# Graph network on one core: all gathered rows by Pool's indirect DMA, none by SyncE and ScalarE

### Which function is being tuned?

```python
def mean_agg(h):                        # inv_deg: 1 / max(in-degree, 1)
    return segment_sum(h[src], dst, num_segments=N) * inv_deg
def conv(h, W_msg, W_edge, W_root, b):
    msg = h[src] @ W_msg + edge_attr @ W_edge
    agg = segment_max(msg, dst, num_segments=N)
    agg = where(isneginf(agg), 0.0, agg)
    return agg + h @ W_root + b
h = maximum(layernorm(x), 0.0)
n1 = mean_agg(h)                        # round 0
n2 = mean_agg(n1)                       # round 1
x = x + 0.5 * n1 + 0.5 * n2
h = maximum(layernorm(x), 0.0)
c1 = leaky_relu(conv(h, W1_msg, W1_edge, W1_root, b1))   # round 2
c2 = leaky_relu(conv(c1, W2_msg, W2_edge, W2_root, b2))  # round 3
return x + c2
```

### Which lines change?

The plan of side groups and all that served it go: the tile `side`, its semaphores, the loops of SyncE and ScalarE that read its rows, and the choice between `side` and `rows` on TensorE. Pool gathers all 1,564 columns in each round, each into its ring slot; the ring slots' semaphores are now one set for each round, counted from zero. In round 0 the node ids beside the gathered rows (`rows[..., D + 1]`) are written by ScalarE, from a copy of its own for each group, and no longer by VectorE. In the nodes' part after round 1 ScalarE copies the windows of chunk k + 1 in step k, where it copied those of chunk k + 2; after the other rounds it stays at k + 2. `start_b` has a tile of its own.

```diff
@@ -44,13 +44,9 @@
 UNIT = 4
 HOTS = 4
 SCANS = 4
-PLAN = {r: {0: (9, 2), 1: (9, 3)} for r in (0, 1)} | {r: {0: (9, 0), 1: (15, 4)} for r in (2, 3)}
 SWEEPS = -(-GROUPS // RING)
 LAST = GROUPS - (SWEEPS - 1) * RING
 W = GRP * P
-TURNS = 14 * RING
-SIDES = {r: {e: (SWEEPS - 1) // span for e, (span, _) in PLAN[r].items()} for r in PLAN}
-ASIDE = {r: {(b + 1) * PLAN[r][e][0] * RING + PLAN[r][e][1]: (e, b) for e in PLAN[r] for b in range(SIDES[r][e])} for r in PLAN}
 TILES = -(-N // P)
 LEFT = N - (TILES - 1) * P
 CHUNK = 7
...
@@ -254,49 +247,17 @@
         def chunk(buffer, q):
             return buffer[:, bass.ds(q * (CHUNK * D), CHUNK * D)].rearrange("p (t d) -> p t d", t=CHUNK)
 
-        def came(r, slot):
-
-            return 16 * sum(min(COLS - g * GRP, GRP) for k in range(r) for g in range(slot, GROUPS, RING) if g not in ASIDE[k])
-
-        def sweeps(engine, r, body):
-
-            marked = sorted({g // RING for g in ASIDE[r]})
-
-            def passed(i):
-
-                return {seat: sum(g // RING < i and g % RING == seat for g in ASIDE[r]) for _, seat in PLAN[r].values()}
-
-            body(0, RING, passed(0), {})
-            next_to = 1
-            for at in marked + [SWEEPS - 1]:
-                if next_to < at:
-                    with engine.Fori(next_to, at) as i:
-                        body(i, RING, passed(at), {})
-                if at >= next_to:
-                    body(at, RING if at < SWEEPS - 1 else LAST, passed(at), {g % RING: ASIDE[r][g] for g in ASIDE[r] if g // RING == at})
-                next_to = at + 1
-
-        def side_rows(engine, r, e, b, p):
-
-            span, seat = PLAN[r][e]
-            at = bass.ds(b * (span * RING * GRP) + (span * RING + seat) * GRP, GRP)
-            for k, row in enumerate(numbers(engine.engine, src_sb[p:p + 1, at], N - 1)):
-                engine.dma_start(side[p:p + 1, e, k, 0:D], tables[r][bass.ds(row, 1), :]).then_inc(side_in[r, e][k % 2], 16)
-
-        def side_sums(engine, r, e):
-
-            for s in range(2):
-                engine.wait_ge(tstored[r][s], 16 * (CHUNKS // 2))
-            span, seat = PLAN[r][e]
-            with engine.Fori(0, SIDES[r][e]) as b:
-                engine.wait_ge(picked[r], b * (span * RING) + (seat + 1))
-                for p in range(P):
-                    side_rows(engine, r, e, b, p)
-
-        def numbers(engine, ap, most=NPAD):
+        def sweeps(engine, body):
+
+            body(0, RING)
+            with engine.Fori(1, SWEEPS - 1) as i:
+                body(i, RING)
+            body(SWEEPS - 1, LAST)
+
+        def numbers(engine, ap):
 
             return nc.values_load_multi_w_load_instructions(
-                ap, engines=[engine], min_val=0, max_val=most,
+                ap, engines=[engine], min_val=0, max_val=NPAD,
                 skip_runtime_bounds_check_because="ranks are below the count of nodes")[1]
 
         block = ctx.enter_context(nc.Block())
...
@@ -354,28 +315,18 @@
                 sp.wait_ge(root_sb[r - 1], CHUNKS)
                 for u in range(2):
                     unit(0, u, UNIT)
-                span, seat = PLAN[r][0]
-                units = 2 * span
-                with sp.Fori(0, SIDES[r][0]) as b:
-                    sp.wait_ge(rows_ps[r], b * (span * RING) + (seat + 1))
-                    for t in range(units):
-                        unit(b * span + (1 + t // 2), t % 2, UNIT)
-                        for p in range(t * P // units, (t + 1) * P // units):
-                            side_rows(sp, r, 0, b, p)
-                with sp.Fori(SIDES[r][0] * span + 1, SWEEPS - 1) as i:
+                with sp.Fori(1, SWEEPS - 1) as i:
                     for u in range(2):
                         unit(i, u, UNIT)
                 unit(SWEEPS - 1, 0, UNIT)
                 unit(SWEEPS - 1, 1, LAST - UNIT)
 
-            side_sums(sp, 0, 0)
             store_table(0)
 
             sp.dma_start(row_cur, cur_r).then_inc(s_row, 16)
             sp.dma_start(row_prev, prev_r).then_inc(s_row, 16)
             sp.wait_ge(flag_row, 3)
             sp.dma_start(flags.rearrange("(p k) -> p k", p=P), row_flag).then_inc(s_flags, 16)
-            side_sums(sp, 1, 0)
             store_table(1)
             sp.wait_ge(s_flags, 16)
             load_units(2)
...
@@ -418,15 +369,13 @@
                     pool.wait_ge(tstored[r][s], 16 * (CHUNKS // 2))
                 used = picked[r] if r in sums else rows_ps[r]
                 for g in range(GROUPS):
-                    if g in ASIDE[r]:
-                        continue
                     if g >= RING:
-                        pool.wait_ge(used, (g - RING if g - RING not in ASIDE[r] else g - 2 * RING) + 1)
+                        pool.wait_ge(used, g - RING + 1)
                     for j in range(GRP):
                         c = g * GRP + j
                         pool.indirect_dma_start(rows[:, g % RING, j, 0:D], None, tables[r][:, :],
                                                 bass.IndirectOffsetOnAxis(src_sb[:, c:c + 1], 0)
-                                                ).then_inc(landed[g % RING], 16)
+                                                ).then_inc(landed[r][g % RING], 16)
 
                 pool.wait_ge(folded[r], COLS)
 
...
@@ -480,6 +429,14 @@
                     norm(0, q - 1, (q - 1) % 2)
             for r in range(ROUNDS):
 
+                def stage_ids(i, n):
+                    for j in range(n):
+                        g = i * RING + j
+                        if after(i, 1):
+                            act.wait_ge(picked[0], g - (RING - 1))
+                        act.copy(rows[:, j, :, D + 1], node1[:, bass.ds(i * (RING * GRP) + j * GRP, GRP)]
+                                 ).then_inc(ids_ready, 1)
+
                 def copy_running(g, slot):
 
                     act.wait_ge(runT_ps[r], g + 1)
...
@@ -497,7 +454,7 @@
                         act.copy(comp[0:D, bass.ds(at, P)], ps[0:D, WIN + slot % 2 * BANK + j * P:WIN + slot % 2 * BANK + (j + 1) * P]
                                  ).then_inc(folded[r], 1)
 
-                def extract(i, n, b, upto):
+                def extract(i, n):
 
                     for j in range(n):
                         g = i * RING + j
...
@@ -505,10 +462,6 @@
                             copy_running(g - 1, j - 1)
                         if after(g, 2):
                             windows(g - 2, j - 2)
-                        if b is not None:
-                            t = upto + j
-                            for p in range(min(t * P // TURNS, P), min((t + 1) * P // TURNS, P)):
-                                side_rows(act, r, 1, b, p)
 
                 if r:
                     act.wait_ge(win_sb[r - 1], CHUNKS)
...
@@ -519,25 +472,18 @@
                     act.wait_ge(const, 12)
                     act.wait_ge(prep, PREP_ALL)
                 act.copy(ids, iota_b[:, :]).then_inc(ids_placed, 1)
-                if r in sums:
-                    act.wait_ge(s_src, 16)
-                    side_sums(act, r, 1)
-                else:
-                    extract(0, RING, None, 0)
-                    span, seat = PLAN[r][1]
-                    with act.Fori(0, SIDES[r][1]) as b:
-                        act.wait_ge(rows_ps[r], b * (span * RING) + (seat + 1))
-                        for t in range(span):
-                            extract(b * span + (1 + t), RING, b, t * RING)
-                    with act.Fori(SIDES[r][1] * span + 1, SWEEPS - 1) as i:
-                        extract(i, RING, None, 0)
-                    extract(SWEEPS - 1, LAST, None, 0)
+                if r == 0:
+                    sweeps(act, stage_ids)
+                elif r in maxima:
+                    sweeps(act, extract)
                     copy_running(GROUPS - 1, LAST - 1)
                     windows(GROUPS - 2, LAST - 2)
                     windows(GROUPS - 1, LAST - 1)
 
                 if r == 0:
                     act.wait_ge(count_steps, 4)
+
+                ahead = 1 if r == 1 else 2
 
                 def starts_of(k):
 
...
@@ -566,7 +512,8 @@
                         first = starts_of(0)
                         act.wait_ge(folded[r], COLS)
                         windows_of(0, 0, first)
-                        windows_of(1, 1, starts_of(1))
+                        if ahead == 2:
+                            windows_of(1, 1, starts_of(1))
                     if has(k, 0):
                         act.wait_ge(win_ps[r], k + 1)
                         if after(k, 2):
...
@@ -592,8 +539,8 @@
                     if not known(k) or k + 1 < CHUNKS:
                         if r:
                             stage_rel(k + 1, 1 - s)
-                    if not known(k) or k + 2 < CHUNKS:
-                        windows_of(k + 2, s, starts_of(k + 2))
+                    if not known(k) or k + ahead < CHUNKS:
+                        windows_of(k + ahead, (s + ahead) % 2, starts_of(k + ahead))
```

(63 more changed lines are left out.)

### Where does the old version spend its time?

The page is one execution under the profiler, slowest core; times in us unless marked ns, Lnnn a source line. Parts: engine busy times, 40 slices in busy tenths (PEclk is TensorE's granted clock), DMA queues, the critical chain, the costliest instruction groups (busy, mean ns, idle before and its releaser), DMA issues.

```text
span 8187.5 us, 163518 instructions
## 1 busy us (share of the span) xinstructions
PE 5181.3 (63%) x25651; PEld 3826.7 (47%) x25651; DVE 3317.3 (41%) x7071; ACT 1435.2 (18%) x4686; POOL 5982.7 (73%) x6395
## 2 busy tenths in 40 slices
PE   3444444445344444444687878787798788878787
PEld 2333333334333333333565556565575565655555
DVE  5444444445433333333433333333343333334335
ACT  1000000001000000000432323232242232323233
POOL 6777777776777777777677777677667777777776
PEclk6555555556555555555687887788887787888888
DMA  3111111112111111111244434343324443434343
GB/s 92 41 41 41 42 41 41 41 41 57 45 41 42 41 42 41 41 42 40 51 92 92 93 91 97 84 98 91 84 69 95 92 92 90 95 88 100 90 98 76
DMA packets 342636, 555.10 MB, mean 68 GB/s; under 512 B 218024, under 2 KB 218024, under 8 KB 316968
## 3 DMA queue, kind: packets, MB, share of 16 engines
q0 software_dynamic: 195584, 300.81, 16.8%
q1 hardware_dynamic: 129284, 243.47, 11.9%
q10 hardware_dynamic: 16932, 3.35, 0.3%
HBM read 522.27 MB, written 24.87 MB: 67 GB/s over the span
## 4 chain that ended last, share of the span: by engine, by line
POOL 39%; issue 19%; PE 15%; ACTq 14%; ACT 6%; SPq 3%; DMA 2%; DVE 1%; DVEq 0%; POOLq 0%
POOL rows L427 39%; ACTq L284 8%; ACTq L298 5%; ACT comp L497 4%; PE ps L682 4%; PE ps L660 4%; PE ps L658 4%; SPq L284 2%; DMA rows<-table,src_sb 1%; PE ps L671 1%; SPq L298 1%; ACT arena L488 1%; ACTq L497 1%; PE ps L744 1%; PE ps L639 1%
## 5 line engine op out<-in xcount | busy, mean ns | idle before, releaser
L427 POOL DMA_INDIRECT rows<-table,src_sb x6112 | 5787.4, 947 | 2055.7 <-issue 1836.6
L639 PE MATMUL ps<-arena,rows 128*98 128x128 f32 (+1 forms) x6096 | 1521.4, 430 | 2120.6 <-DMA rows<-table,src_sb 1384.2
L639 PEld LDWEIGHTS ps<-arena,rows 128*98 128x98 f32 (+1 forms) x6096 | 1266.4, 277 | 2398.2 <-DVE comp L866 2008.7
L881 DVE TENSOR_TENSOR_SCAN arena<-arena,ps 96x512 f32<-96x512 f32 x782 | 997.6, 1276 | 2509.9 <-PE ps L660 2479.7
L866 DVE TENSOR_TENSOR comp<-comp,ps 98x128 f32 (+1 forms) x3128 | 894.9, 286 | 2184.4 <-PE ps L639 1869.3
L682 PE MATMUL ps<-arena 128*96 128x128 f32 x6256 | 1022.3, 317 | 422.4 <-ACT arena L488 419.2
L658 PE MATMUL ps<-arena,we 32*96 32x512 f32 x1564 | 1020.7, 737 | 325.8 <-DMA side<-table 207.8
L660 PEld LDWEIGHTS ps<-ident,rows 128*96 128x96 f32 x6128 | 823.3, 188 | 728.5 <-issue 728.5
L682 PEld LDWEIGHTS ps<-arena 128*96 128x96 f32 x6256 | 880.7, 196 | 481.5 <-issue 421.7
L849 DVE TENSOR_TENSOR arena<-ps,meta 128x512 f32<-128x512 f32 x1564 | 1050.6, 672 | 29.6 <-issue 25.9
L660 PE MATMUL ps<-ident,rows 128*96 128x128 f32 x6128 | 1011.9, 317 | 0.0
(11 more groups left out here) (91 smaller groups left out, 1074.7 us busy)
## 6 DMA issues: line engine op xcount, KB each, us to landing
side<-table SPq DMA_DIRECT2D x10240, 0.4 KB
arena<-flags SPq DMA_DIRECT2D x194, 768.0 KB
side<-table ACTq DMA_DIRECT2D x8192, 0.4 KB
rows<-table,src_sb POOLq DMA_INDIRECT x6112
arena<-in_eat SPq DMA_DIRECT2D x194, 256.0 KB
table<-arena SPq DMA_DIRECT2D x56, 336.0 KB, 2.8
out<-xs SPq DMA_DIRECT2D x13, 336.0 KB
xs<-in_x SPq DMA_DIRECT2D x6, 672.0 KB, 6.0
```

The source lines that it names most:

```text
L427: pool.indirect_dma_start(rows[:, g % RING, j, 0:D], None, tables[r][:, :], bass.IndirectOffsetOnAxis(src_sb[:, c:c + 1], 0)).then_inc(lan ...
L639: m = pe.matmul(ps[0:w, at + k * P:at + (k + 1) * P], got[:, k, 0:w], hot[:, j % HOTS, k, :], start=True, stop=True)
L881: dve.tensor_tensor_scan(run[:, slot % SCANS], fe[0:D, slot // UNIT, q * W:(q + 1) * W], ps[0:D, ROWS + slot % 2 * BANK:ROWS + slot % 2 * ...
```

### How long did it take before?

| | before |
|---|---|
| measured, median of 3 | 8177.62 us (8175.39 to 8180.76) |
| the profiled execution | 8189.3 us, span 8187.5 us |
| POOL busy | 5982.7 us (73%), of it L427 5787.4 us |
| PE busy | 5181.3 us (63%) |
| DVE busy | 3317.3 us (41%) |
| ACT busy | 1435.2 us (18%) |
| first gather of rounds 1, 2, 3 starts | 2043.6, 4071.2, 6153.3 us |
| last gather of rounds 2, 3 ends | 6035.8, 8116.4 us |
| 400 to 1600 us (round 0): PE busy, granted clock | 591 us, 0.51 |
| 4300 to 5900 us (round 2): PE busy, granted clock | 1302 us, 0.81 |

### What happened to the run time?

Change in run time: +0.81%.

| | before | after |
|---|---|---|
| median, lowest to highest of 8 runs each | 8180.81 us (8175.39 to 8197.90) | 8249.60 us (8246.96 to 8251.08) |
| profiled span | 8187.5 us | 8249.5 us |
| gathers of rounds 0, 1, 2, 3, first start to last end | 1911.6, 1907.5, 1969.6, 1963.0 us | 1956.2, 1954.3, 1952.2, 1952.2 us |
| stretches without gathers: 0 to 1, 1 to 2, 2 to 3, after the last | 72.2, 120.1, 112.5, 71.2 us | 71.2, 117.8, 111.9, 73.5 us |

The ratio after to before is 1.0081 (95% interval 1.0070 to 1.0092): slower by 69 us. By the two profiles the kernel lost 44.7 and 46.8 us in the gathers of rounds 0 and 1 and gained 17.4 and 10.8 us in those of rounds 2 and 3. The last gather of round 2 before ended at 6040.8 us; the 6035.8 us of the table ahead of the prediction is the end of an earlier one.

The account below looks back on a forecast made before the run. The prediction took Pool's gathers to bound rounds 0 and 1, and the side reads on ScalarE and SyncE to bound rounds 2 and 3 until near each round's end; 100 - 18 + 3 = +85 us gave 8263 us, range 8243 to 8290.

Parts of the forecast that it names:

- +100 for rounds 0 and 1: Rounds 0 and 1: 40 columns more each on the Pool's path at 1.251 us, +50 us a round, +100 together.
- -18 for rounds 2 and 3: Rounds 2 and 3: without side reads Pool sets the pace, 1,956 us against 1,965, -9 us a round, -18 for both.
- +3 for a small part: After round 1: ScalarE copies windows one chunk ahead instead of two, same work per chunk, +3 us allowed.
- The other way out, a faster Pool without side reads: Rival, all rounds: side reads slow Pool's issue; column falls to 1.235 us, 100 us less, about 8160 us; no chance stated.
- the price given for rounds 2 and 3 keeping their pace: Alternative for rounds 2 and 3: they keep 5.05 us a group, time nearer 8300 us; no chance stated.
- the register loads and issues of the side reads on ScalarE and SyncE: Rounds 2 and 3: these, with ScalarE's window copies, were said to be the bound, Pool at 2% of the chain.
- Pool's pace without side reads: Rounds 2 and 3: Pool expected to gather 1,564 columns at 1.251 us each, in 1,956 us, with TensorE following.
- the node ids on ScalarE: Round 0: node ids move from VectorE to ScalarE, idle there; expected to change nothing.

### Why was the prediction right in its direction and a little high?

The kernel became slower by 69 us, 8249.6 us against 8180.8 us; the forecast was 85 us and 8263 us, as +100 for rounds 0 and 1, -18 for rounds 2 and 3 and +3 for a small part. The main cause: Pool, whose gathers follow one another without a wait in rounds 0 and 1, got 80 more columns there, at 1.25 us each. On one chip the gathers of round 0 grew from 1907.8 to 1957.4 us and those of round 1 from 1903.7 to 1954.4 us when all side groups went, 100.3 us together, in one profiled execution of each. With the side groups of rounds 0 and 1 kept and those of rounds 2 and 3 given to Pool, the kernel was faster than before by 22 us (ratio 0.9971); with all of them given to it the ratio was 1.0089, and the step between the two, for the 80 columns alone, is some 97 us. So rounds 0 and 1 carry the loss, and rounds 2 and 3 give part of it back.

*Rounds 0 and 1, +100 us.* The prediction took 80 columns times 1.251 us, since Pool was idle there only by its own issue time. That was right, by the 100.3 and 97 us above. The Trainium skill (Perfetto Trace Analysis, DMA Optimizations) says that where descriptor generation is the bottleneck, balancing DMAs across the engines that can issue them may help. By that rule taking the balance away costs time; these rounds agree, +100 us for 80 columns. Rounds 2 and 3, told below, do not, with both engines helping.

*The other way out, a faster Pool without side reads.* It was priced at 100 us. With all 18,432 side reads left out and the same columns gathered, round 0 took 1910.7 us against 1911.8 us with them, where the forecast's price would be 24 us less: nothing of it. The whole kernel then took 104 us less than before, about what the stalls of rounds 2 and 3 told below come to.

*Rounds 2 and 3, -18 us.* This is the step that missed, in its cause and in part in its size. The size: the gain was worked out from the length of the gathers in one profiled execution, and that of round 2 was read 5 us short (it ended at 6040.8, not 6035.8 us), which hides some 2 us of the gain. With the side groups of rounds 2 and 3 alone given to Pool, the kernel gained 22 us (ratio interval 16 to 31 us), and 100 us lost less 69 us in all leaves 31 us. The profiled pair on one chip gave 17 us, but that execution of before, 8171.7 us, was near the fast end of a spread from 8168 to 8193 us. So the gain is between 17 and 31 us, and the 18 us are at its low end. Before spreads over 22 us in its eight runs, after over 4 us; that the stalls vary and make the difference is likely, but not shown. The two traces of before, of 8171.7 and 8189.3 us, have 100 and 103 us of stalls: the second is slower by the pace of its gathers, which take some 16 us more over the four rounds, and hardly by its stalls. Nor is the price given for rounds 2 and 3 keeping their pace, 8300 us at 5.05 us a group, in the traces: before's 391 groups in 1969.6 and 1963.0 us are 5.04 and 5.02 us each, and rounds that kept their length would have given 8281 us.

The cause: the prediction took the register loads and issues of the side reads on ScalarE and SyncE for the bound of these rounds, because the chain of waits ran through them and ScalarE's copies while Pool had 2% of it. The runs show otherwise. Pool, off the chain, was stalled for want of a ring slot 11 times, for 103 us in both rounds together; for the rest of the time it kept its pace of 1.251 us a column. Give Pool SyncE's groups and leave ScalarE's 3: no stall, 1941 us a round, 8139 us in all. Give it ScalarE's and leave SyncE's 5: SyncE's groups still come up to 23.8 us late for TensorE, and still Pool stalls 0.7 us in all, 1931 us a round, 8123 us in all, better than before or after. Only the two together stall. ScalarE's reads hold its copies back: in 1,600 us of round 2 TensorE waits 203 us for them with both engines' side reads, 114 us with ScalarE's alone, and not visibly with SyncE's alone. With both, TensorE starts on a group 22 us (median) after its last gather, against 5 us in the other two kernels; then SyncE's late group fills the ring and stops Pool for up to 18.8 us. Without the stalls each side group of rounds 2 and 3 saves its 5 us of gathers, as in rounds 0 and 1; with them the 16 groups saved 80 us and lost 99.5, the 103 us less the pauses of 0.3 us that stand before every gather anyway.

That the sum came out near all the same is in part luck. What it needed was the length of these rounds before and Pool's pace without side reads, and the second was right: in after Pool sets the pace at 1.248 us a column and TensorE, which waits for rows 88 times in 1,600 us, follows. What bound the rounds before does not enter. The same reading would have gone wrong for a part of the change: with ScalarE's reads kept, which were most of that chain, it gives little gain, and the kernel gained 53 us.

*The small parts.* Nothing was forecast for the node ids on ScalarE, and round 0's column cost 1.2508 us in after, 1.2518 us in before on a chip of the same pace. For one chunk less ahead after round 1, 3 us were allowed as a cost. The stretch without gathers was 117.8 and 116.2 us with one chunk ahead and 118.2 to 123.1 us with two: no cost, if anything a gain of some 3 us. So 3 to 6 of the 16 us between forecast and measurement lie here, and most of the rest in rounds 2 and 3.

The two profiles set side by side, 1.2482 us a column in rounds 2 and 3 of after against 1.2510 us before, look as if the change had made gathers cheaper. It had not: putting back the shared semaphores, or the old place of the tiles, left it at 1.2481 us, and on a single chip the kernel before and its code without side groups have the same 943 ns a gather in round 1 and 943.6 ns in rounds 2 and 3. In a comparison on the same chip this falls out.

### What carries over to other kernels?

Where an engine has no idle time but its own issue, price work moved to it at its full period: 80 columns at 1.251 us were 100 us here. A chain of waits that runs through an engine does not make that engine the limit if a ring stands between it and the one that sets the pace: count the stalls of the pace setter (here 103 us), and ask what fills the ring and what makes it late, since two delays that are each hidden can cost only together. When two profiles differ by a quarter of a per cent in one instruction's mean (0.9458 and 0.9436 us here), run both kernels on one chip before looking for the reason in the code.

### What did the runs show of the hardware?

The gathers' pace went with the chip, not with the code. In rounds 2 and 3 the mean gather took 0.9458 or 0.9459 us in four kernels on one chip, 0.9436 us in two kernels on a second and 0.9436 us in two on a third. From one gather to the next that is 1.2507 against 1.2482 us; over 6,256 gathers the difference is some 16 us, a quarter of the effect studied. Whether it belongs to the chip itself or to something that stays the same for the runs of one session isn't settled. A column got cheaper from round 0 to round 2 in every kernel (1.2508, 1.2496, 1.2482 us in after), for which no run has a reason. By the Trainium skill (Perfetto Trace Analysis, DMA Instruction — SWDGE (GPSIMD)) the profiler's end of such a DMA is when the last descriptor is written, not when the data have moved. The page of after agrees: a gather shows 0.945 us busy, and its data land 2.4 us after issue.

```profile
rows<-table,src_sb POOLq DMA_INDIRECT x6256, 2.4
```
